# A new order of work for one batch of cross-attention, with tiled products next to each other and the router's logits as four column tiles

### What is the reference?

```python
q, k, v = x @ Wq.T + bq, context @ Wk.T + bk, context @ Wv.T + bv     # 16 heads of 32
attn = softmax(einsum('bihd,bjhd->bhij', q, k) * SCALE)
x = x + einsum('bhij,bjhd->bihd', attn, v).reshape(B, NQ, 512) @ Wo.T + bo
y = layernorm(x)
logits = einsum('bsd,ed->bse', y / norm(y), c_norm) + einsum('bsd,ed->bse', y, w_route)
gates = top_2_softmax(logits)
x = x + einsum('bse,bsed->bsd', gates, experts(y))
```

### What does the change do?

Each engine gets a new list for a whole batch, in which steps may cross from one group's place to the next: the third place ends after score 6, and scores 7 to 11 of that group stand in the fourth. The query projection of the fourth group moves to the first place. Tiled products stand next to each other more often. The copies that stack the keys are split in two functions. GpSimd does all five adding steps of a group in its own place for the first three. The logits become four products with 32 columns of weights each, into four partition stripes of one bank; ScalarE copies the bank to SBUF, and two products with a 0/1 matrix add the stripes and turn the result. The diff is cut to the matrix engine's order, the logits and two samples of the others.

```diff
-                def logits(b, qt):
+                def logits(b):
...
-                    out, full = claim(f"lg{qt}", b)
...
+                    out, full = claim("lgs", b)
+                    wait_free(pe, "yT0", b)
+                    wait_free(pe, "yT1", b)
...
                     for c in range(DC):
-                        last = pe.matmul(out[0:QP, 0:2 * E], y_T[:, c, QP * qt:QP * (qt + 1)], rw[:, c, :],
-                                         start=c == 0, stop=c == DC - 1)
+                        last = pe.matmul(out[HD * c:HD * (c + 1), 0:NQ], rw[:, c, :], y_T[:, c, :], start=True, stop=True)
+                    last.then_inc(full, 1)
+
+                def turn_logits(b):
...
+                    out, full = claim("lg", b)
+                    wait_free(pe, "lgs", b)
+                    for qt in range(QT):
+                        last = pe.matmul(out[0:QP, 2 * E * qt:2 * E * (qt + 1)], lg_parts[:, QP * qt:QP * (qt + 1)],
+                                         pick[:, :], start=True, stop=True)
                     last.then_inc(full, 1)
...
+                def keep_parts(b):
...
+                    act.activation(lg_parts[:, :], bank_of("lgs", b)[:, 0:NQ], ACT.Copy).then_inc(freed("lgs", b), 1)
```

GpSimd's adding steps, and the split of the key copies:

```diff
                 def third(g, b):
-                    add_step(g - 1, 3)
-                    add_step(g - 1, 4)
                     add_step(g, 0)
+                    y_rsqrt(b - 1)
                     add_step(g, 1)
                     add_step(g, 2)
+                    add_step(g, 3)
+                    add_step(g, 4)
...
-                def stack_k(g):
+                def stack_k_high(g):
...
+                def stack_k_low(g):
```

More of the change, by code:

```diff
@@ L68 @@
 OS = 5
+CONSTS = 5
 MAXIMA = ("X0", "X1", "X2")
@@ L104, in bank_plan @@
         if t == 0:
[L105 to L107 removed]
+            order += [("X0", g + 1, None), ("K0", g + 2, 4), ("V4", b, 0), ("Q", g + 2, 4), ("X1", g + 1, None),
+                      ("den", g - 1, 4), ("K1", g + 2, 0), ("V5", b, 1), ("Q", g + 3, 4), ("X2", g + 1, None),
+                      ("lgs", b - 2, 1), ("mT", g + 1, 3), ("lg", b - 2, 4)]
         elif t == 1:
[L109 to L111 removed]
+            order += [("X0", g + 1, None), ("K0", g + 2, 4), ("X1", g + 1, None), ("xT0", b + 1, 4),
+                      ("K1", g + 2, 1), ("den", g - 1, 0), ("O0", b - 1, 4), ("X2", g + 1, None),
+                      ("O1", b - 1, 4), ("xT1", b + 1, 0), ("mT", g + 1, 2), ("X0", g + 2, None)]
         elif t == 2:
[L113 to L114 removed]
+            order += [("K0", g + 2, 4), ("X1", g + 1, None), ("K1", g + 2, 4), ("Q", g + 2, 0), ("V0", b + 1, 4),
+                      ("X2", g + 1, None), ("den", g - 1, 4)]
         elif t == 3:
[L116 to L118 removed]
+            order += [("Q", g + 2, 1), ("mT", g, 2), ("V1", b + 1, 3), ("X0", g + 1, None), ("K0", g + 2, 4),
+                      ("X1", g + 1, None), ("K1", g + 2, 4), ("yT0", b - 1, 1), ("yT1", b - 1, 0),
+                      ("den", g - 1, 2), ("V2", b + 1, 4), ("X2", g + 1, None), ("V3", b + 1, 4),
+                      ("mT", g + 1, 1)]
         if g == GROUPS - 1:
@@ L185, in expert_phase @@
         psum_p = sb("psum_p", [P, 2, GH, NQ])
-        zone_c = here[0] = here[0] + 2 * (GH - 1) * NQ * 4
+        after_sums = here[0]
+        mneg = sb("mneg", [GH * QT, QP], F32R)
+        here[0] = after_sums + 864
+        lg_parts, pick = sb("lg_parts", [P, NQ]), sb("pick", [P, 2 * E])
+        zone_c = here[0] = after_sums + 2 * (GH - 1) * NQ * 4
         wo_h, wo_l = sb("wo_h", [P, DC, D], F32R), sb("wo_l", [P, DC, D], F32R)
@@ L417, in load_res, with load_next_x, load_next_res, load_next_ctx @@
                     sp.dma_start(x_res[0:QP, :, :], xv[b]).then_inc(res_in, 16)
+                def load_next_x(b):
+                    if b < B:
+                        load_x(b)
+                def load_next_res(b):
+                    if 1 <= b < B - 1:
+                        load_res(b)
+                def load_next_ctx(b):
+                    if b < B:
+                        for c in range(CC):
+                            load_ctx(b, c)
                 def store_x1(b):
@@ L449, in stack_k @@
                     sp.wait_ge(kh_done, 2 * (g + 1))
+                    if g >= 2:
+                        sp.wait_ge(s_full, 12 * (g - 1))
+                    for row in (0, 2 * HD):
+                        for j in range(GH):
+                            sp.dma_start(kst[row:row + HD, i, j, :].bitcast(F32),
+                                         kh_s[HD * j:HD * (j + 1), i, :].bitcast(F32)).then_inc(kst_in[i], 16)
+                def stack_k_low(g):
+                    if not 0 <= g < GROUPS:
+                        return
+                    i = g % 2
                     wait_free(sp, "K0", g)
@@ L453, in stack_k @@
                         sp.wait_ge(s_full, 12 * (g - 1))
[L454 to L457, removed]
+                    for j in range(GH):
+                        sp.dma_start(kst[HD:2 * HD, i, j, :].bitcast(F32),
+                                     kl_s[HD * j:HD * (j + 1), i, :].bitcast(F32)).then_inc(kst_in[i], 16)
                 def spread_q(g):
@@ L496, in load_pieces, with before @@
                         sp.dma_start(lo.bitcast(F32), src).then_inc(ew_in[n], 16)
-                for g in range(-2, GROUPS + LAST):
-                    t, b = g % NG, g // NG
+                def before(g):
                     if g == GROUPS - NG:
@@ L512, in _, with after @@
                         load_pieces(E + 2, 2 * E)
[L513 to L541, removed]
+                def after(g):
                     if g == GROUPS - 2:
@@ L544, in _, with first, second, third @@
                         load_pieces(0, E)
+                def first(g, b):
+                    stack_q(g + 1)
+                    stack_k_low(g + 1)
+                    spread_q(g + 2)
+                    load_next_res(b - 1)
+                    stack_k_high(g + 1)
+                    put_max(g + 1)
+                    spread_q(g + 3)
+                    stack_q(g + 2)
+                    stack_k_low(g + 2)
+                def second(g, b):
+                    stack_k_high(g + 1)
+                def third(g, b):
+                    load_next_ctx(b + 2)
+                    put_max(g)
+                    store_x1(b - 1)
+                    stack_q(g + 1)
+                    stack_k_low(g + 1)
+                    stack_k_high(g + 1)
+                    spread_q(g + 2)
+                    put_max(g + 1)
+                def fourth(g, b):
+                    stack_k_low(g + 1)
+                    spread_q(g + 2)
+                    load_next_x(b + 2)
+                    stack_q(g + 1)
+                    store_xn(b - 1)
+                    stack_k_high(g + 1)
+                    put_max(g + 1)
+                for g in range(-2, GROUPS + LAST):
+                    before(g)
+                    (first, second, third, fourth)[g % NG](g, g // NG)
+                    after(g)
                 wait_full(sp, "O1", B - 1)
@@ L886, in o_hi @@
                                    bias=bv_s[:, g % NG:g % NG + 1]).then_inc(oh_done, 1)
+                def keep_parts(b):
+                    if not 0 <= b < B:
+                        return
+                    wait_full(act, "lgs", b)
+                    if b:
+                        wait_full(act, "lg", b - 1)
+                    act.activation(lg_parts[:, :], bank_of("lgs", b)[:, 0:NQ], ACT.Copy).then_inc(freed("lgs", b), 1)
                 def y_apply(b):
@@ L957, in first @@
                     k_hi(g + 2, 0)
+                    exps(g, 0)
+                    v_out(b, 4)
+                    exps(g, 1)
                     q_hi(g + 2)
-                    exps(g, 0)
-                    exps(g, 1)
                     exps(g, 2)
                     exps(g, 3)
-                    v_out(b, 4)
+                    ln_apply(b + 1)
                     exps(g, 4)
+                    o_copy(g - 1)
                     exps(g, 5)
-                    o_copy(g - 1)
                     k_hi(g + 2, 1)
-                    ln_apply(b + 1)
+                    v_out(b, 5)
                     exps(g, 6)
                     exps(g, 7)
-                    v_out(b, 5)
                     o_hi(g - 1)
+                    q_hi(g + 3)
+                    keep_parts(b - 2)
+                    max_out(g + 1)
                     exps(g, 8)
                     exps(g, 9)
-                    max_out(g + 1)
                     exps(g, 10)
@@ L993, in second @@
                     exps(g, 7)
-                    o_hi(g - 1)
+                    xT_part(b + 1, 1)
                     exps(g, 8)
                     exps(g, 9)
-                    xT_part(b + 1, 1)
+                    max_out(g + 1)
+                    o_hi(g - 1)
                     exps(g, 10)
-                    max_out(g + 1)
                     exps(g, 11)
@@ L1003, in third, with fourth @@
```

(248 more changed lines are left out.)

91 lines of the change are left out of this document (44 added, 47 removed).

### What did one profiled run look like?

The page is one execution under the profiler, slowest core; times in us unless marked ns, Lnnn a source line. Parts: engine busy times, 40 slices in busy tenths (PEclk is TensorE's granted clock), DMA queues, the critical chain, the costliest instruction groups (busy, mean ns, idle before and its releaser), DMA issues.

```text
span 1544.8 us, 34359 instructions
## 1 busy us (share of the span) xinstructions
PE 1453.1 (94%) x11588; PEld 1139.7 (74%) x11588; DVE 994.5 (64%) x1423; ACT 849.7 (55%) x1807; POOL 1074.5 (70%) x917
## 2 busy tenths in 40 slices
PE   3899999999999999999999999999999687999997
PEld 3667777777777777777777777777777455989896
DVE  5576757676767676767666676667676567444443
ACT  4456555565555565656565655555555362555554
POOL 3367777777777777777777777777777642766775
PEclk9999999999999999999999999999999777999999
DMA  5444444454536363535454535353535473777785
GB/s 180 123 108 127 129 132 135 125 142 117 158 101 174 95 172 100 168 101 161 108 156 114 163 97 163 104 164 107 160 95 146 124 270 49 138 142 130 144 142 85
DMA packets 134953, 206.75 MB, mean 134 GB/s; under 512 B 33808, under 2 KB 70832, under 8 KB 134656
## 3 DMA queue, kind: packets, MB, share of 16 engines
q1 hardware_dynamic: 120544, 173.20, 40.9%
q0 software_dynamic: 14240, 31.35, 11.3%
HBM read 64.29 MB, written 38.66 MB: 67 GB/s over the span
## 4 chain that ended last, share of the span: by engine, by line
PE 79%; POOL 8%; DVE 4%; ACT 4%; issue 3%; DMA 1%; SPq 1%; POOLq 0%; ACTq 0%; DVEq 0%
PE M L379 12%; PE S L1725 11%; PE M L381 11%; PE M L380 11%; PE O L1741 9%; POOL psum_p L583 6%; PE M L1702 4%; ACT pr L867 2%; PE M L1759 2%; PE M L1976 2%; PE M L1995 2%; PE M L1977 2%; PE M L1978 2%; PE M L1996 2%; PE M L1997 2%
## 5 line engine op out<-in xcount | busy, mean ns | idle before, releaser
L583 POOL TENSOR_TENSOR psum_p<-psum_p,pr 125x896 f32<-125x896 f32 x254 | 536.5, 2112 | 153.0 <-ACT pr L867 130.3
L867 ACT ACTIVATE pr<-S 125x448 f32<-125x448 f32 x768 | 385.1, 540 | 173.2 <-PE S L1725 157.0
L1170 DVE TENSOR_REDUCE mx_parts<-M 112x2 f32<-112x1024 f32 x256 | 302.7, 1220 | 106.2 <-PE M L1702 106.2
L1725 PEld LDWEIGHTS S<-qst,kst 128*125 128x125 f32 x1536 | 223.7, 189 | 109.8 <-ACT pr L867 57.1
L1725 PE MATMUL S<-qst,kst 128*125 128x224 f32 x1536 | 285.7, 293 | 14.2 <-ACT pr L867 12.4
L580 POOL TENSOR_TENSOR psum_p<-pr 125x896 f32<-125x896 f32 x64 | 135.0, 2109 | 132.4 <-ACT pr L867 132.4
L1741 PE MATMUL O<-pr,v 125*32 125x224 f32 x3072 | 184.0, 361 | 1.9 <-ACT pr L867 1.9
L1174 DVE TENSOR_REDUCE mx_parts<-M 112x4 f32<-112x952 f32 x128 | 141.2, 1145 | 64.0 <-PE M L1702 64.0
L835 ACT ACTIVATE kh_s<-M,bk_s 128x376 fp32r<-128x376 f32 (+1 forms) x128 | 73.5, 574 | 190.9 <-PE M L381 190.9
L379 PE MATMUL M<-ctx_h,wk_h 128*128 128x376 f32 (+1 forms) x384 | 139.6, 364 | 1.0 <-DVE ql_s L1149 0.6
L380 PE MATMUL M<-ctx_l,wk_h 128*128 128x376 f32 (+1 forms) x384 | 132.7, 346 | 0.0
(11 more groups left out here) (253 smaller groups left out, 3042.4 us busy)
## 6 DMA issues: line engine op xcount, KB each, us to landing
kst<-kh_s SPq DMA_DIRECT2D x512, 93.8 KB, 2.3
kst<-kl_s SPq DMA_DIRECT2D x256, 93.8 KB, 2.2
ctx_r<-ctxT SPq DMA_DIRECT2D x48, 375.0 KB, 4.2
qst<-qh_s SPq DMA_DIRECT2D x128, 112.0 KB, 3.0
rows_d<-x_res SPq DMA_DIRECT2D x32, 448.0 KB, 4.3
w_l<-w SPq DMA_DIRECT2D x16, 512.0 KB, 7.9
x_ln<-x SPq DMA_DIRECT2D x17, 448.0 KB, 4.7
q_own<-qh_s SPq DMA_DIRECT2D x256, 28.0 KB, 1.9
```

Of the source, the lines that this page charges most:

```text
L583: pool.tensor_tensor(out=total, in0=total, in1=tiles[half], op=ALU.add).then_inc(sum_step, 1)
L867: act.activation(pr[0:KP, (3 * g + p) % 2, j, :, :], S[0:KP, n % SB, 0:2 * NQ].rearrange("p (i n) -> p i n", i=2), ACT.Exp).then_inc(exp_d ...
L1170: dve.tensor_reduce(mx_parts[0:QP, pair, u, 0:1], M[0:QP, pair, 0:FIRST_KEYS], AX.X, ALU.max).then_inc(max_done, 1)
L1725: last = pe.matmul(S[0:KP, n % SB, NQ * h:NQ * (h + 1)], kst[:, i, j, o:o + KP], qst[:, i, j, :], start=True, stop=True)
```

### What were the times without the change?

| what | before |
|---|---|
| time, median of 3 runs | 1539.64 us (1538.95 to 1547.55) |
| profiled execution, span | 1544.8 us |
| busy: PE, DVE, ACT, POOL | 1453.1, 994.5, 849.7, 1074.5 us |
| one batch, 598.5 to 671 us: PE, DVE, ACT, POOL busy | 71.24, 50.55, 41.84, 54.72 of 72.50 us |
| PE idle ahead of scores, from 100 to 1240 us, for ACT | 11.0 us in 34 waits |
| PE idle ahead of denominators, same stretch, for POOL | 10.4 us in 14 waits, the longest 2.6 us |

### What was predicted before the run?

The matrix engine was taken as the bound; edges 1.0, joins 0.75 and logits 0.75 us gave together 2.5 us per batch, times 16 batches 40 us, to 1500. With 5 given back: 1505 us, range 1486 to 1526.

### Did it help?

Faster: a run takes 3.2% less time than it did.

The kernel took 1491.66 us (median of four runs, 1488.93 to 1493.43) against 1541.24 for the kernel before on the same chip: a ratio of 0.9675, with a 95% interval from 0.9645 to 0.9706. That is 49.6 us less. The profiled executions have spans of 1487.1 and 1544.8 us, 57.7 apart. Executions of one kernel differ by some microseconds among themselves, and the one profiled before is the longest of its four, so a total from these two traces is some 8 us larger than the difference of the medians.

The account below looks back on a forecast made before the run.

Parts of the forecast that it names:

- The matrix engine as the bound: Per batch of 72.5 us the matrix engine has 71.24 us of work; what it is spared comes off nearly in full.
- Fewer edges and more joins: Matrix engine, per batch: stretches of tiled products 20 to 15 saves 1.0 us; joins one to six saves 0.75 us.
- The logits at 12 us: Logits, per batch: 1.50 us becomes 0.38 for four column tiles plus 0.38 for the turn, saving 0.75 us.
- Five us given back for new waits at the denominators: Fourth group takes five scores from the third, so softmax sums run close to the denominators needing them: 5 us lost.
- the denominators would wait for GpSimd's sums: Two 2.63 us waits per batch would cost 84 us, giving about 1584; slower had chance 0.06.
- that copy: Copy between the logits' column tiles and the turn: falls to ScalarE, which has room.

### Why the total was right, and which of its terms were not

**The main cause is the new order.** With the old logits put back into the new order the kernel took 1492.4 us, with the new ones 1491.7: of the 49.6 us gained, the order alone brings 49.9 (from 1542.3, the kernel before on that chip). What the order saves is, from the traces, about 24 us by tiled products that stand together, 12.5 by waits that went, and 4 to 15 by the clock. The new logits alone, in the old order, brought 9.3 us, but on top of the new order only 0.8. The forecast was 1505 us, 35 less than before, with a range of 1486 to 1526 that holds the result. It was a sum of terms, and they fared differently.

**The matrix engine as the bound: right.** The forecast took the time to follow the work of the matrix engine, which is busy for nearly all of a batch. Its busy time fell by 58.9 us while the others' stayed, and the profiled span fell by 57.7.

**Fewer edges and more joins: right, 28 us forecast and about 24 by what three of them cost.** A stretch is a run of tiled products between full 128x128 ones, and has an edge at either end; a join is a column-tiled product right behind another. The forecast counted five stretches fewer per batch and five joins more, at 0.20 and 0.15 us. With three denominator products moved one step away from their values, in the new order with the old logits, the time rose from 1492.4 to 1506.6 us: 4.7 us for one stretch and one join, or, as an estimate, about 24 for five. The Trainium skill says in "TensorEngine Tiling (Array Packing)", Key Properties, that changing the tiling mode, not only the tile, drains the engine. The trace agrees: a values product holds it for 0.78 us ahead of a denominator of the same tiling, but for 0.90 ahead of a full product, and also ahead of the row-tiled maxima.

**The logits at 12 us: wrong, 0.8 us, which is within what executions differ by.** The matrix engine's share was sized well: 1.50 us per batch became 0.38 and 0.41. The failing step was to take that off the time. The key projection behind needs the bank of the turned logits, and VectorE empties it at its own place in its list; that wait is 7.5 us in 13 batches after, and not among the waits with the old logits in the new order. What was still gained in the middle is partly lost again behind it: in the last two batches the turn waits for ScalarE's copy, 6.3 us over two waits. The forecast had given that copy no time since ScalarE had room.

**Five us given back for new waits at the denominators: wrong place, wrong sign.** The forecast feared that the denominators would wait for GpSimd's sums. Such waits are not in the middle after; the 5.5 us of before went, and so did 7.0 us of waits for exponentials. The lists of ScalarE and GpSimd were moved along with the matrix engine's. With two denominators of the old order moved behind their values in the matrix engine's list alone, three scores came to stand in a row and waited for exponentials (12.1 us from 213 to 1150 us, 6.7 before in the same stretch), and nothing was gained: a batch at full clock took 73.6 us, as before.

**The half clock: left out, about 15 us between the two traces and less between the medians.** Before, 11 batches of the middle ran 3.4 us each at a granted clock of 0.5 (1.2 instead of 2.4 GHz); such a batch took 75.0 us, one without 73.6. After, there were none, with the new order and the old logits one, with the old order and the new logits none. So in these traces either half of the change removes nearly all of them. The sizes 0.20, 0.15 and 1.50 were all read at full clock, and so the sum could not hold it. But the execution profiled before is the longest of its four. Over 29 executions of the kernel before, on three chips, the mean granted clock ran from 0.962 to 0.976 and the time fell with it, from 1551.0 us at the lowest to 1537.4 at the highest; the change had 0.975 to 0.978. Of the 49.6 us between the medians the clock thus explains about 4 (1541.2 less 1537.4), or 7 by a straight line through the 29, read at 0.9765, as an estimate.

Together, from the traces: about 24 us for edges and joins, 15 for the clock, 12.5 for old waits, and for the logits 9.4 (0.72 in 13 batches) less 7.5 for the new wait: 53 of the 57.7 us by which the two profiled spans differ. The terms overlap, since a wait takes up what an edge would cost: the same three moves with the new logits in place cost 4.5 us instead of 14.2. That the total came within 14 us of the forecast is partly luck, two groups of misses of opposite sign: about 11 us too many for the logits, and on the other side 12 us of old waits, 5 given back for nothing, and the clock.

Not settled: what in the old order together with the old logits sets off the half clock, and which of the moves in the other engines' lists took each of the old waits away. Neither was tried by itself. The price of the other two stretches and joins was not measured either.

### What carries over to other kernels?

Price a neighbour change on a busy matrix engine by start-to-start times, and then ask of each saving which engine must have emptied the next bank by then: the same three moves cost 4.5 or 14.2 us, by whether such a wait stood behind them. Products of the same tiling belong next to each other, but scores that feed another engine must stay spread out, so its list may have to move too; two joins without that gained nothing. Look at the granted clock of single batches before adding terms at full clock, and at that of all timed executions before taking a clock's share from one trace.

### What was not expected of the hardware?

The clock of the matrix engine fell to half with the engine at work. In the batch with the logits at 588.5 us of the profile before, it is half from 591.8 to 595.2 us, and from the logits to the end of that stretch the engine shows one idle time, of 0.17 us:

```profile
588.53 1.65 PE L1636 MATMUL M<-rw,y_T 128*112 128x16 f32 x16
590.03 0.67 PE L1725 MATMUL S<-qst,kst 128*125 128x224 f32 x4
590.54 0.26 PE L1711 MATMUL M<-id_s,mx 112*8 112x112 f32 x1
590.97 0.50 PE L1702 MATMUL M<-kh_s,q_own 32*112 32x512 f32 x4 [0.17 <-issue]
591.39 0.37 PE L379 MATMUL M<-xT_h,wq_h 128*128 128x224 f32 x1
...
592.43 0.41 PE L379 MATMUL M<-xT_h,wq_h 128*128 128x224 f32 x1
```

The last form is recorded at 0.27 us within a run of its like at full clock (816.91 us, below) and at 0.41 here; from one such product to the next it is 0.11 and 0.21 us. What stood ahead were narrow products: 16 columns moving in the logits, a single small transpose, and tiled maxima. That alone is not the cause. The two batches from 813.6 and 887.3 us have the same products there, with 0.16 us of idle time at the same place, and stayed at full clock:

```profile
813.60 1.66 PE L1636 MATMUL M<-rw,y_T 128*112 128x16 f32 x16
815.11 0.68 PE L1725 MATMUL S<-qst,kst 128*125 128x224 f32 x4
815.62 0.26 PE L1711 MATMUL M<-id_s,mx 112*8 112x112 f32 x1
816.04 0.50 PE L1702 MATMUL M<-kh_s,q_own 32*112 32x512 f32 x4 [0.16 <-issue]
816.47 0.37 PE L379 MATMUL M<-xT_h,wq_h 128*128 128x224 f32 x1
...
816.91 0.27 PE L379 MATMUL M<-xT_h,wq_h 128*128 128x224 f32 x1
```

What tells them apart is not shown.
